# Cross attention of a decoder layer: three fp32 products become fp32r split products, and the loads change order

**Trace summary.** The page is one execution under the profiler, slowest core; times in us unless marked ns, Lnnn a source line. Parts: engine busy times, 40 slices in busy tenths (PEclk is TensorE's granted clock), DMA queues, the critical chain, the costliest instruction groups (busy, mean ns, idle before and its releaser), DMA issues. The chain is left out here.

```text
span 833.6 us, 30456 instructions
## 1 busy us (share of the span) xinstructions
PE 774.9 (93%) x12874; PEld 647.8 (78%) x12874; DVE 511.4 (61%) x1088; ACT 435.2 (52%) x905; POOL 317.7 (38%) x393
## 2 busy tenths in 40 slices
PE   5899999999999789989999999995999999999996
PEld 5788788888888567767777776763898898898894
DVE  5778767788867777666676766633563453354342
ACT  5645344554554468787878878863531321332330
POOL 3523334433432532352232233213543552562462
PEclk9999999999999999999999999997999999999999
DMA  7110202023101112432311322302320220120110
GB/s 277 53 53 27 68 11 77 6 74 129 38 28 40 41 52 91 130 120 68 122 63 63 118 70 79 136 28 95 121 77 1 75 75 17 59 75 0 51 52 25
DMA packets 31454, 58.07 MB, mean 70 GB/s; under 512 B 3872, under 2 KB 4128, under 8 KB 31392
## 3 DMA queue, kind: packets, MB, share of 16 engines
q1 hardware_dynamic: 31392, 57.18, 20.6%
HBM read 44.59 MB, written 12.58 MB: 69 GB/s over the span
## 5 line engine op out<-in xcount | busy, mean ns | idle before, releaser
L287 POOL TENSOR_TENSOR a_stage<-a_stage,a_rs 128x512 f32<-128x512 f32 x64 | 65.8, 1047 | 109.5 <-DVE a_rs L468 109.3
L1002 DVE TENSOR_REDUCE b_mx<-bank 128x8 f32<-128x384 f32 x128 | 67.8, 550 | 23.5 <-PE bank L1131 23.5
L1473 ACT ACTIVATE c_relu<-bank 128x256 f32<-128x256 f32 x64 | 24.3, 380 | 101.2 <-PE bank L119 101.2
L936 ACT ACTIVATE b_probT<-bank 128x512 f32<-128x512 f32 x128 | 66.4, 605 | 20.5 <-PE bank L1144 20.3
L874 POOL TENSOR_TENSOR b_kmask<-b_k_flat,b_place_of 128x1024 f32<-128x1024 f32 x32 | 60.0, 1896 | 37.2 <-PE bank L1131 37.2
L119 PE MATMUL bank<-c_xT_hi,e_up_hi 128*128 128x256 f32 x256 | 72.6, 284 | 1.5 <-DVE c_xT_lo L1528 1.5
L119 PE MATMUL bank<-c_xT_lo,e_up_hi 128*128 128x256 f32 x256 | 72.4, 283 | 0.0
L119 PE MATMUL bank<-c_xT_hi,e_up_lo 128*128 128x256 f32 x256 | 72.3, 283 | 0.0
L341 ACT ACTIVATE a_stage<-a_stage 128x512 f32<-128x512 f32 x64 | 40.1, 630 | 52.9 <-DVE a_stage L460 52.4
L1006 DVE TENSOR_TENSOR b_prob<-bank,b_mx 128x384 f32<-128x384 f32 x128 | 67.5, 548 | 0.0
L1144 PE MATMUL bank<-ident,b_prob 128*128 128x128 f32 x512 | 63.9, 278 | 1.9 <-ACT b_oT L941 1.8
(11 more groups left out here) (201 smaller groups left out, 2114.5 us busy)
## 6 DMA issues: line engine op xcount, KB each, us to landing
a_xin<-in_x SPq DMA_DIRECT2D x8, 512.0 KB, 3.9
a_xres<-in_x SPq DMA_DIRECT2D x16, 256.0 KB, 3.3
after_attention<-a_yo SPq DMA_DIRECT2D x16, 256.0 KB, 2.0
b_xin<-after_attention SPq DMA_DIRECT2D x16, 256.0 KB, 2.7
b_xres<-after_attention SPq DMA_DIRECT2D x16, 256.0 KB, 3.6
b_cin<-in_ctx SPq DMA_DIRECT2D x16, 256.0 KB, 3.2
b_cin_v<-in_ctx SPq DMA_DIRECT2D x16, 256.0 KB, 2.8
after_window<-b_yo SPq DMA_DIRECT2D x16, 256.0 KB, 3.0
```

The costliest lines, as they stand in the source:

```text
L287: pool.tensor_tensor(prob[:, r], prob[:, r], rs[:, r].unsqueeze(2).to_broadcast([P, GH, SEQ]), ALU.mult).then_inc(prob_ready, 1)
L936: act.activation(probT[:, r], work.tile(u)[:].rearrange("p (g t) -> p g t", t=P), ACT.Copy)\
L1002: dve.tensor_reduce(mx[:, r, :], scores_of(r), AX_X, ALU.max).then_inc(mx_ready, 1)
```

**Old kernel.**

- median of 3 runs: 834.27 us (833.76 to 836.68)
- profiled execution: 835.31 us, span 833.6 us
- PE busy: 774.9 us (93%)
- DVE busy: 511.4 us (61%)
- ACT busy: 435.2 us (52%)
- POOL busy: 317.7 us (38%)
- 410 to 500 us: PE, DVE, ACT, POOL busy: 85.71, 61.39, 71.59, 27.56 us

**Task.**

```python
# x = x + xattn(layernorm(x), ctx_4096); B, C, T = 32, 64, 512; 8 heads of 8 channels, window 16
q = einsum('oc,bct->bot', Wq, x) + bq          # 64 x 64 weights on the channel axis
k = einsum('oc,bct->bot', Wk, cond) + bk
v = einsum('oc,bct->bot', Wv, cond) + bv
k, v = pad(k, 8 left, 7 right), pad(v, 8 left, 7 right)
k_win, v_win = k[:, :, idx], v[:, :, idx]      # idx = t + 0..15
dots = einsum('bhdt,bhdtw->bhtw', qh, k_win) * 8 ** -0.5
out = einsum('bhtw,bhdtw->bhdt', softmax(dots), v_win)
return einsum('oc,bct->bot', Wo, out) + bo
```

**Change tried.** The query (from the second tile on), key (from the third on) and output products become three fp32r passes each. ScalarE writes the high parts (a copy into an fp32r tile), GpSimd the low parts of weights, cond rows and normalised rows (fp32 minus high), VectorE the low part of the turned output rows; it is this that now frees bank Z. The normalisation itself moves from ScalarE to VectorE as one `tensor_scalar`, and the two small GpSimd steps for its shift go. The next key rows are loaded once GpSimd has read the old ones, and the value rows' load is issued ahead of `load_x`. Several semaphores are merged, in the feed-forward part too, without other effect on the order there.

```diff
 # gpsimd
+        def weights_low():
+            pool.wait_ge(biases_ready, 3)
+            pool.tensor_tensor(w_hl[1][:], w_sb[:], w_hl[0][:].bitcast(F32), ALU.subtract).then_inc(w_lo, 1)
+        def cond_low(m):
+            wait(pool, chi_ready, m - 1)
+            pool.tensor_tensor(c_hl[1][:], cin[:], c_hl[0][:].bitcast(F32), ALU.subtract).then_inc(clo_ready, 1)
+        def rows_low(m):
+            wait(pool, xhi_ready, m)
+            pool.tensor_tensor(x_hl[1][:], xln[:], x_hl[0][:].bitcast(F32), ALU.subtract).then_inc(xlo_ready, 1)
...
         def slot(i):
+            if isinstance(i, int) and i == 0:
+                weights_low()
+            elif real(i + 1):
+                cond_low(i + 1)
+            if real(i + 1):
+                rows_low(i + 1)
             if real(i + 2):
                 add_norm(i + 2)
 # sync
         def load_key(m):
-            work.wait_full(sp, "K", m - 1)
+            if isinstance(m, int) and m <= 2:
+                work.wait_full(sp, "K", m - 1)
+            else:
+                wait(sp, clo_ready, m - 2)
...
                 load_key(i + 2)
+            if real(i + 1):
+                load_value(i + 1)
             if real(i + 3):
                 load_x(i + 3)
-            if real(i + 1):
-                load_value(i + 1)
 # scalar
+        def rows_high(m):
+            wait(act, xln_ready, m + 1)
+            work.wait_full(act, "Q", m - 1)
+            act.activation(x_hl[0][:], xln[:], ACT.Copy).then_inc(xhi_ready, 1)
+        def cond_high(m):
+            wait(act, c_loaded, 16 * m + 16)
+            work.wait_full(act, "K", m - 1)
+            act.activation(c_hl[0][:], cin[:], ACT.Copy).then_inc(chi_ready, 1)
...
-            act.activation(oT[:], work.tile("Z")[:], ACT.Copy).then_inc(work.freed_sem("Z"), 1)
+            act.activation(oT[0][:], work.tile("Z")[:], ACT.Copy).then_inc(ohi_ready, 1)
...
             v_out(i, 1)
             if real(i + 2):
-                apply_norm(i + 2)
+                cond_high(i + 2)
+                rows_high(i + 2)
 # vector
+        def oT_low(m):
+            wait(dve, ohi_ready, m + 1)
+            dve.tensor_tensor(oT[1][:], work.tile("Z")[:], oT[0][:].bitcast(F32), ALU.subtract)\
+               .then_inc(work.freed_sem("Z"), 1)
...
             for r in range(1, 4):
                 max_of(m, p, r)
                 less_max(m, p, r - 1)
+                if r == 2 and real(turned):
+                    oT_low(turned)
             less_max(m, p, 3)
...
-            softmax_of(i, 1)
+            softmax_of(i, 1, i - 1)
+            if real(i + 2):
+                apply_norm(i + 2)
             if real(i - 1):
                 y_out(i - 1)
 # tensor: query, key and project
-            pe.matmul(work.tile("Y")[:], w_two["o"], oT[:], start=True, stop=True).then_inc(work.full_sem("Y"), 1)
+            split3(pe, work.tile("Y")[:], split_weights(3), lambda b, k: oT[b][:], 1).then_inc(work.full_sem("Y"), 1)
```

More of the change, by code:

```diff
@@ L127 @@
 WindowPool = namedtuple("WindowPool", "constants add_norm spread_keys rest")
-WindowAct = namedtuple("WindowAct", "scale_biases apply_norm k_out q_out rest")
-WindowVector = namedtuple("WindowVector", "groups layernorm clear_pads softmax_of rest")
+WindowAct = namedtuple("WindowAct", "scale_biases weights_high rows_high k_out q_out rest")
+WindowVector = namedtuple("WindowVector", "groups layernorm apply_norm clear_pads softmax_of rest")
 WindowTensor = namedtuple("WindowTensor", "key query query_read scores values rest")
@@ L398, in scalar @@
                 q_out(d + 1, 0)
-            else:
-                window.apply_norm(1)
             for r in range(4):
@@ L414, in scalar @@
             if d == DUOS - 2:
-                window.apply_norm(0)
                 window.scale_biases()
+        window.weights_high()
+        window.rows_high(1)
     def vector(dve, window):
@@ L529, in vector @@
             values_out(d, 1)
+            if d == DUOS - 2:
+                window.apply_norm(0)
             if not more:
@@ L538, in vector @@
                     x_lo(d + 2, p)
+        window.apply_norm(1)
         y_out(DUOS - 1, 1)
@@ L713, in window_phase @@
     bv_diag, bq_scaled, bo_all = sb("bv_diag", [P, P]), sb("bq_scaled", [P, 1]), sb("bo_all", [P, 1])
-    pow_half, eps, minus = (sb(n, [P, 1]) for n in ("pow_half", "eps", "minus"))
+    pow_half, eps = sb("pow_half", [P, 1]), sb("eps", [P, 1])
     carrier = sb("carrier", [P, 1])
@@ L718, in window_phase @@
     stats, mv = sb("stats", [P, 6]), sb("mv", [P, 2])
-    veps, rstd, shift = (sb(n, [P, 1]) for n in ("veps", "rstd", "shift"))
+    veps, rstd = sb("veps", [P, 1]), sb("rstd", [P, 1])
     xln, k_flat = sb("xln", [P, DIM]), sb("k_flat", [P, DIM])
@@ L724, in window_phase @@
     prob = [ctx.enter_context(nc.sbuf_tensor(f"b_prob{i}", [P, 4, 2 * HQ, KROWS], F32, side="right")) for i in range(2)]
+    w_hl = [ctx.enter_context(nc.sbuf_tensor(f"b_w_{part}", [P, 4, P], F32R, side="right")) for part in ("hi", "lo")]
+    c_hl, x_hl = ([ctx.enter_context(nc.sbuf_tensor(f"b_{n}_{part}", [P, DIM], F32R, side="right")) for part in ("hi", "lo")]
+                  for n in ("cin", "xln"))
     mx = sb("mx", [P, 4, 2 * HQ])
@@ L728, in window_phase @@
     o_rows = sb("o_rows", [P, 4, P])
-    oT = sb("oT", [P, DIM])
+    oT = [sb("oT_hi", [P, DIM], F32R), ctx.enter_context(nc.sbuf_tensor("b_oT_lo", [P, DIM], F32R, side="right"))]
     yo, y_stored = out.rows[:, 0, :], out.stored[0]
@@ L745, in window_phase @@
         sem(n) for n in ("x_loaded", "w_loaded", "bias_loaded", "c_loaded", "cv_loaded"))
-    const_step, band_ready, place_ready, pow_ready = (
-        sem(n) for n in ("const_step", "band_ready", "place_ready", "pow_ready"))
-    pads_zeroed, ones_ready, outside_ready = sem("pads_zeroed"), sem("ones_ready"), sem("outside_ready")
+    const_step, place_ready, pads_zeroed = sem("const_step"), sem("place_ready"), sem("pads_zeroed")
     biases_ready, bo_ready = sem("biases_ready"), sem("bo_ready")
@@ L752, in window_phase @@
     xln_ready = sem("xln_ready")
+    w_lo, chi_ready, clo_ready = sem("w_lo"), sem("chi_ready"), sem("clo_ready")
+    xhi_ready, xlo_ready = sem("xhi_ready"), sem("xlo_ready")
+    ohi_ready = sem("ohi_ready")
     kmask_ready = sem("kmask_ready")
@@ L818, in constants @@
             if part == 0:
-                pool.memset(pow_half[:], -0.5).then_inc(pow_ready, 1)
-                pool.memset(eps[:], LN_EPS).then_inc(pow_ready, 1)
-                pool.memset(minus[:], -1.0).then_inc(pow_ready, 1)
+                pool.memset(pow_half[:], -0.5).then_inc(const_step, 1)
+                pool.memset(eps[:], LN_EPS).then_inc(const_step, 1)
                 pool.memset(head_of[:], 1.0).then_inc(const_step, 1)
@@ L827, in constants @@
                     pool.memset(kmask[:, :, c], 0.0).then_inc(pads_zeroed, 1)
-                pool.wait_ge(const_step, 3)
+                pool.wait_ge(const_step, 5)
                 pool.affine_select(out=head_of[:], in_=head_of[:], compare_op=ALU.is_ge, fill=0.0, base=0,
                                    pattern=[[-XHD, 2 * XH]], channel_multiplier=1).then_inc(const_step, 1)
-                pool.memset(outside[:, 0, 0:PADL], -1.0).then_inc(outside_ready, 1)
-                pool.memset(outside[:, 1, P - QB + PADL:P], -1.0).then_inc(outside_ready, 1)
-                pool.wait_ge(const_step, 4)
+                pool.memset(outside[:, 0, 0:PADL], -1.0).then_inc(const_step, 1)
+                pool.memset(outside[:, 1, P - QB + PADL:P], -1.0).then_inc(const_step, 1)
+                pool.wait_ge(const_step, 8)
                 pool.affine_select(out=head_of[:], in_=head_of[:], compare_op=ALU.is_ge, fill=0.0, base=XHD - 1,
                                    pattern=[[XHD, 2 * XH]], channel_multiplier=-1).then_inc(const_step, 1)
-                pool.wait_ge(outside_ready, 2)
-                pool.wait_ge(const_step, 5)
+                pool.wait_ge(const_step, 9)
             elif part == 1:
@@ L842, in constants @@
                                        pattern=[[1, KEYS]], channel_multiplier=-1).then_inc(const_step, 1)
-                    pool.wait_ge(const_step, 6 + j)
+                    pool.wait_ge(const_step, 10 + 2 * j)
                     pool.affine_select(out=rows, in_=rows, compare_op=ALU.is_ge, fill=MASKED, base=WIN - 1,
-                                       pattern=[[-1, KEYS]], channel_multiplier=1).then_inc(band_ready, 1)
-                    pool.wait_ge(band_ready, j + 1)
+                                       pattern=[[-1, KEYS]], channel_multiplier=1).then_inc(const_step, 1)
+                    pool.wait_ge(const_step, 11 + 2 * j)
             else:
                 pool.memset(vaug, 0.0).then_inc(const_step, 1)
-                pool.wait_ge(const_step, 10)
+                pool.wait_ge(const_step, 18)
                 for e in range(2):
                     pool.memset(vaug[e * KROWS:(e + 1) * KROWS, :, :, 2 * XHD + e:2 * XHD + e + 1], 1.0)\
```

(72 more changed lines are left out.)

**Estimate beforehand.** In-order, nearly always busy TensorE bounds the cross attention. A slot's minus 0.48, minus 0.55 and plus 1.0 us give about minus 0.5 over 15 slots; the ends may cost 1 us, some wait may be hidden: 833.0 us, range 825 to 841.

**Effect.** Run time went up by 0.8%.

The changed kernel takes 841.61 us (median of nine runs, 839.53 to 844.76) against 834.27 us before (832.7 to 837.88): a ratio of 1.008, 95% interval 1.0057 to 1.0102. It is slower by 7.3 us; 833.0 us (825 to 841) was forecast.

What follows compares the result with a forecast made beforehand.

Steps and rivals of the forecast that it cites:

- The new work fits into idle time and lies off the path: Cross attention: added work on ScalarE and GpSimd, and the normalisation moved to VectorE, fit those engines' idle time, costing nothing.
- way to a slower kernel: Transposes' wait paid whole, GpSimd late for the key product: 0.5 us a slot, 842 us; slower by over 0.5%: 0.27.
- The output product's new wait: Fourth group of probability transposes waits for VectorE's subtraction to free the turned rows' bank: about 1.0 us a slot.
- some slots hide a part of the wait: Some slots may hide part of the bank's wait; if it were all hidden, the savings alone would give about 818 us.
- The fp32r products: Three fp32 products in each of some 15 slots become three fp32r passes: 0.16 us saved a product, 0.48 a slot.
- The value rows in time: Cond rows for the values product, requested before the residual rows, arrive in time: 0.45 to 0.6 us gained a slot.
- The ends: Entry, where first query rows need three engines in turn, and last output product, awaiting a subtraction: 1 us together.

**Why the prediction was wrong.**

The forecast was no change, 833.0 us within 825 to 841; the kernel took 841.61 us, 7.3 us more than before.

**"The new work fits into idle time and lies off the path": the step that failed.** The forecast put the added work on ScalarE and GpSimd at nothing. It was read from the even slots (a slot is the work on one tile of the cross attention), and it is true there: ten slots took 158.86 us before and 158.77 after, and the gains and the new wait cancel. It was not asked which slots have other work on GpSimd. In slot 4 the low part of the key rows, which is new work, is queued on GpSimd behind a 2.35 us piece of the feed-forward weights, and TensorE stands still for 2.87 us before the key product, once. With that piece alone moved one slot later, everything else as changed, the kernel took 834.49 us, 1.0008 times the time before (0.9985 to 1.003): the whole loss was gone. The forecast's way to a slower kernel did name the right product, kept waiting by GpSimd, and 842 us, but as 0.5 us in each slot with the cond rows' gain lost; the wait came once and the gain came too, so that its 842 us lies near the measured time by luck.

**How far this wait accounts for the 7.3 us.** Moving the piece gave 7.1 us by the medians, 6.0 by the ratios to the unchanged kernel. Directly it gives back 3.0 us of one stretch, 4.4 against a run in which the clock fell too. The granted clock may explain up to 2.3 us more, by an estimate from the runs of the kernel before. If it does, 0.4 to 1.8 of the 7.1 us stay without a place. The last two slots were shorter as well in that trace (33.85 us against 35.06 at the same clock), and the edit also unrolled one more slot of GpSimd's program; neither was tried apart.

The kernel before lost time in the same stretch, 17.98 and 17.40 us against 15.9 for an even slot. Its own trace shows why, in TensorE's row (start and length in us, with the wait in brackets):

```profile
356.36 0.63 PE L1144 MATMUL bank<-ident,b_prob 128*128 128x128 f32 x4 [1.82 <-ACT b_oT L941]
```

ScalarE had copied a piece of the same weights (354.53 to 355.59) ahead of the turned output rows, after waiting 3.21 us for its load. That wait is gone with the change and the one for GpSimd stands in its place, so that against the kernel before this stretch is longer by only 1.0 us (18.99 against 17.98, both at a clock of 1.00), or 2.9 where the clock fell (20.33 against 17.40). The last two slots add 1.3 to 2.1 us and the way out 0.3 to 0.9 (both told below), and the lower mean clock about 1.8 by the estimate. Some of these overlap, so the shares are rough. With the piece moved the stretch takes 15.94 us, 1.5 to 2.0 less than before. What takes that back in the median isn't shown: the one trace of that kernel is of the shortest of its ten executions.

**The output product's new wait, predicted at 1.0 us a slot: right.** Bank Z holds the turned output rows. It is now freed by VectorE's subtraction, which comes after VectorE's second less_max (the subtraction of the row maximum from a group of scores), and TensorE's fourth group of probability transposes waits for it. From the start of turn_back, just ahead of the transposes, to the query product it was 2.24 us before and 3.30 after (turn_back at 450.02 and query at 452.26; 455.87 and 459.17): 1.06 us. With the output product alone back in fp32 the kernel took 823.7 us, and with the subtraction one less_max earlier 830.54 us. This wait is why nothing was gained in the even slots: the change less this one split is 1.2% faster than before. The forecast also let some slots hide a part of the wait. Its own terms, nothing in the slots and 1 us at the ends, add up to 834.8 us, and the step from there to 833.0 had no row behind it; in two traces with this order of VectorE's work the wait stands in all 15 slots, 14.4 us together in each.

**The fp32r products, predicted at 0.16 us each: mis-sized, but the sum held.** Three passes were put at 3 x 0.23 us. The first takes 0.31 to 0.33, so that the query product took 0.80 us against 0.86, the key product 0.78 against 0.86, and the output product 0.88 against 0.95, only 0.06 to 0.08 less. Each saves a similar amount in the unit ahead of it, which the forecast hadn't counted: the values ahead of the output product took 1.03 us against 1.12, and the sixteen transposes ahead of the key product 1.72 against 1.81. The Trainium skill, FP8 and Floating Point Precision, section TensorE Precision Notes, says that true fp32 takes four passes through the array; the trace agrees roughly, with 0.86 us for fp32 and 0.23 us for a later fp32r pass, 3.7 times.

**The value rows in time, predicted at 0.45 to 0.6 us a slot: right in kind, put too small, and laid to the wrong part.** In one even slot, from the key product's start to the values' start it was 1.60 us before (460.18 to 461.78) and 0.78 after, of which 0.08 is the product: 0.74 us. Over the ten even slots the kernel before gained 0.64 us a slot by the loads' order alone. The profile's wait shows less (0.58 there), because it counts only idle time behind the product's modelled end. The forecast credited the new order of the loads. With the order put back the changed kernel took 842.67 us and kept the gain (no wait for the value rows shows); with the order alone the kernel before took 828.01 us. Either the order or the early normalisation on VectorE is enough.

**The ends, predicted at 1 us together: too low.** In the entry no cost stands clear of the scatter: the first turn_back starts at 320.5 to 325.1 us in three traces with the old entry, and at 320.4 to 326.7 in five with the changed one. The last two slots took 36.33 us against 35.00 with the granted clock at 0.95 in both, and 35.06 (with the loads' order put back) against 32.95 at 1.00. The last slot pays bank Z's wait without a key or query product to save on. The way out took 269.5 and 270.0 us against 269.2. The last output product there waits for VectorE's subtraction, as forecast, in the changed kernel's trace for

```profile
PE bank L119 <- DVE b_oT_lo L1048: 1.4, 1, 1.4
```

where the kernel before waited 0.7 us for ScalarE's copy. None of this was tried by itself.

**The granted clock: left out.** It was at the lower of its two levels, 1.2 GHz instead of 2.4, for somewhat more of the time (mean 0.9828 for 0.9861). With the loads' order put back it fell around the end of TensorE's 2.88 us of idle and was 0.55 for the 3 us that followed; with VectorE's subtraction one step earlier it fell after 2.84 us of idle and was 0.50 for 3 us. The Trainium skill, TensorE: Matmul & The Clock Gate, section Part 1: The HAM clock gate (the "warmup" mystery), says that the clock is gated by how busy TensorE has lately been and knows these two levels. These two traces agree. In the changed kernel's own trace the clock stayed at 1.00 after 2.87 us of idle, and with the output product back in fp32 it did after 2.79, so an idle of this length makes it fall in some executions only. Why the mean clock of the changed kernel is lower isn't shown beyond this.

**What to carry to other kernels.**

Where the work of an in-order engine is extended, look at the irregular slots as well as the even ones: list what else that engine has queued there (weights of the next phase, first and last slots), and put the piece that the bottleneck waits for ahead of it. When a second reader must now free a buffer, find the unit that takes the buffer next and the place in that reader's program order where the release happens; one step earlier was worth 11 us here. Two ways to the same gain don't add up, so each part of a change deserves a run by itself.

**What the runs showed of the hardware.**

A split product of 512 columns isn't three equal passes: behind another kind of work its first pass held TensorE 0.31 to 0.33 us, the others 0.23.

In the changed kernel VectorE's normalisation from SBUF took 0.54 us as a rule (median of 16), and 2.50 us once, while GpSimd worked in SBUF; it ended just after GpSimd's instruction did. GpSimd's row in the changed kernel's timeline:

```profile
361.43 2.38 POOL L1331 TENSOR_TENSOR e_up_lo<-e_up_f,e_up_hi 128x1024 fp32r<-128x1024 f32 x1
```

And VectorE's, with the row that follows:

```profile
361.59 2.50 DVE L1031 TENSOR_SCALAR b_xln<-b_xin,b_mv,b_rstd 128x512 f32<-128x512 f32 x1
364.01 0.74 DVE L1079 SCALAR_TENSOR_TENSOR b_yo<-bank,b_bo_all,b_xres 128x512 f32<-128x512 f32 x1
```

The Trainium skill, SBUF — State Buffer, section Who interferes with whom, describes a port pair that VectorE and GpSimd share, which a tensor_scalar can take in a 2-port mode (the normalisation is a tensor_scalar; its mode isn't shown here); whichever issues first holds the pair for its whole instruction, and the other is blocked. The trace agrees: GpSimd's instruction started first, 361.43 against 361.59 us, and ended at 363.81, VectorE's at 364.09. Moving the normalisation from ScalarE to VectorE brought it within reach of this; in an even slot it cost nothing, since GpSimd's pair there ended at 459.77 us and the normalisation began at 459.95. With the output product back in fp32, where the slots are shorter and the two overlap, its median was 0.70 us.
